# A third PSUM buffer and paced weight loads in a join, and expert slabs requested later, in a two-layer transformer on eight cores

## The diff under test

It does four things. The third join takes three PSUM buffers for its projection in place of two (the first join, which has `values`, keeps two). Its four `late` loads, the first weights of the last feed-forward, are no longer all requested once the join's own weights have landed, but one each after residual tiles 1, 5, 9 and 13. The output projection requests no slab; slabs 0 and 1 are requested at the start of the routing, in place of 1, 2 and 3. Slabs 2 and 3 are requested in `stage_moe`, behind the gathers of the first block's rows.

```diff
@@ stage_join
-            py = [K.ps(es, f"{tag}_py{i}", [128, D]) for i in range(2)]
+            NY = 3 if values is None else 2
+            py = [K.ps(es, f"{tag}_py{i}", [128, D]) for i in range(NY)]
...
-            return py[i % 2] if src is not None else yb[i % 3]
+            return py[i % NY] if src is not None else yb[i % 3]
...
-                    if late:
-                        g.wait_ge(*w_ld(1))
-                    for tile, source, sig in late:
+                    for n, (tile, source, sig) in enumerate(late):
+                        g.wait_ge(*x_done(4 * n + 1))
                         g.dma_start(out=tile, in_=source).then_inc(sig.h, 16)
...
-                        if k >= 2:
-                            t.wait_ge(*x_done(k - 1))
+                        if k >= NY:
+                            t.wait_ge(*x_done(k - NY + 1))
                         for h in range(2):
                             for dt in range(NDT):
-                                mm = t.matmul(py[k % 2][:, h * 512:(h + 1) * 512],
+                                mm = t.matmul(py[k % NY][:, h * 512:(h + 1) * 512],
@@ stage_moe
                 rows_of(0)
+                for part, source, sig in fetch:
+                    g.dma_start(out=part, in_=source).then_inc(sig.h, 16)
                 for j in range(NB):
                     if j + 1 < NB:
                         rows_of(j + 1)
@@ build_fused_program
         stage_wo_rms(K, "B2", attn_o, (wo, wo_ld2), res, WB["ln2"], WB["gate_wT"], hrow, L,
-                     slab(0))
+                     ())
...
         stage_route(K, L, pri, route, w12, slots, w_idx, x_idx,
-                    slab(1) + slab(2) + slab(3))
+                    slab(0) + slab(1))
...
-        stage_moe(K, hrow, WB["w13"], WB["w2"], wsl, wsl_ld, w2_ld, w_idx, x_idx, ys)
+        stage_moe(K, hrow, WB["w13"], WB["w2"], wsl, wsl_ld, w2_ld, w_idx, x_idx, ys, slab(2) + slab(3))
```

More of the change, by code:

```diff
@@ L1181, in stage_route, with stage_moe @@
             K.end(q, n)
-def stage_moe(K, hrow, w13, w2, wsl, w_ld, w2_ld, w_idx, x_idx, ys):
+def stage_moe(K, hrow, w13, w2, wsl, w_ld, w2_ld, w_idx, x_idx, ys, fetch):
     nc = K.nc
```

## The program it belongs to

```
x = x + ln(attention(ln(x)))                       # 16 heads, causal
x = x + ln(moe_block(ln(x)))                       # attention, then 8 experts, top 2
x = x + ln(wkv(ln(x)))                             # recurrent time mixing
x = x + ln(ffn_with_lora(ln(x)))                   # 1024 -> 4096 -> 1024, top 1 of 8 adapters

# in moe_block, after its own attention:
x = x + attn @ wo.T
h = rmsnorm(x); p = softmax(h @ gate_w.T); topw, topi = top_k(p, 2); normalise topw
out += (silu(h @ w1[e].T) * (h @ w3[e].T)) @ w2[e].T * weight_of(token, e)    # for each e
```

## Baseline

| | before |
|---|---|
| median of 3 runs | 3686.39 us (3666.34 to 3745.16) |
| profiled execution, its own time | 3682.7 us |
| its span, slowest core (core 5) | 3681.0 us |
| spans of the 8 cores | 3617.5 to 3681.0 us |
| TensorE busy in the span | 2789.1 us (76%) |
| VectorE, ScalarE, GpSimd busy | 1410.9, 1287.9, 781.6 us |
| mean granted clock of core 5 | 0.882 |
| time to landing, median: w13 part and w2 part of a slab of expert 0 | 28.3 and 35.0 us |
| time to landing of the five weight loads of the first join, in order of issue (wv, wk, wq, cos, sin) | 12.2, 16.6, 30.2, 35.8, 40.1 us |
| third join, 3110 to 3140 us: VectorE and ScalarE busy, DMA share | 18.55 and 18.58 of 30 us, 0.34 |
| third join, 2990 to 3050 us: DMA share | 0.96 and 1.02 |
| output projection, 1165 to 1265 us: DMA share | 0.80 to 0.88 |

### Profiler output for the unedited kernel

The page is one execution under the profiler, slowest core; times in us unless marked ns, Lnnn a source line. Parts: engine busy times, 40 slices in busy tenths (PEclk is TensorE's granted clock), DMA queues, the critical chain, the costliest instruction groups (busy, mean ns, idle before and its releaser), DMA issues. The chain is left out here.

```text
span 3681.0 us, 46656 instructions; the slowest of 8 cores (3617.5 to 3681.0 us)
## 1 busy us (share of the span) xinstructions
PE 2789.1 (76%) x16360; PEld 1463.7 (40%) x16360; DVE 1410.9 (38%) x1695; ACT 1287.9 (35%) x1722; POOL 781.6 (21%) x775
## 2 busy tenths in 40 slices
PE   4999976688786659888969898990056725699998
PEld 2333322322222347566746676760022312344343
DVE  3465555455554511111111111117878844110011
ACT  3467654366564401111101111113644524312221
POOL 1133330244542022111211121213035520000000
PEclk8999988888898879899989999995578868799999
DMA  7100017300002844778593845119311165510011
GB/s 159 27 1 1 1 29 206 115 1 1 1 1 58 249 87 89 146 147 152 107 182 84 161 95 113 36 36 319 137 26 24 20 114 171 120 46 18 29 46 40
DMA packets 83391, 312.43 MB, mean 85 GB/s; under 512 B 26336, under 2 KB 27232, under 8 KB 73056
## 3 DMA queue, kind: packets, MB, share of 16 engines
q0 software_dynamic: 42560, 169.79, 25.7%
q1 hardware_dynamic: 40608, 139.66, 10.7%
HBM read 774.23 MB, written 78.64 MB: 232 GB/s over the span
## 5 line engine op out<-in xcount | busy, mean ns | idle before, releaser
L1277 PE MATMUL M_pg<-M_xT,M_w 128*128 128x256 bf16 x2944 | 377.9, 285 | 122.9 <-DMA M_w<-b_w,B_widx 122.8
L1305 ACT ACTIVATE M_gs<-M_pg 128x512 f32<-128x512 f32 x184 | 109.9, 597 | 895.3 <-PE M_pg L1277 895.3
L1333 DVE TENSOR_TENSOR M_g<-M_gs,M_pg 128x512 bf16<-128x512 f32 x184 | 126.6, 688 | 750.4 <-PE M_pg L1287 750.4
L1277 PEld LDWEIGHTS M_pg<-M_xT,M_w 128*128 128x128 bf16 x2944 | 296.6, 102 | 180.7 <-issue 128.8
L1287 PE MATMUL M_pg<-M_xT,M_w 128*128 128x256 bf16 x2944 | 361.8, 277 | 0.0
L1256 PE MATMUL M_py<-M_w,M_g 128*128 128x512 bf16 x1472 | 332.6, 379 | 0.0
L325 ACT ACTIVATE B_E<-B_pss 128x1024 bf16<-128x1024 f32 (+1 forms) x320 | 276.4, 897 | 146.2 <-PE B_pss L305 144.3
L325 ACT ACTIVATE A_E<-A_pss 128x1024 bf16<-128x1024 f32 (+1 forms) x320 | 274.5, 899 | 112.1 <-PE A_pss L305 110.9
L1287 PEld LDWEIGHTS M_pg<-M_xT,M_w 128*128 128x128 bf16 x2944 | 294.2, 100 | 40.4
L1237 POOL DMA_INDIRECT M_w<-b_w,B_widx x92 | 91.2, 991 | 850.7 <-PE M_py L1256 838.6
L1489 PE MATMUL D_psi<-D_U,D_wi 128*128 128x512 bf16 x1024 | 244.9, 382 | 8.3 <-DMA D_bt<-d_BT 8.3
(11 more groups left out here) (281 smaller groups left out, 4060.9 us busy)
## 6 DMA issues: line engine op xcount, KB each, us to landing
xm<-J_x SPq DMA_DIRECT2D x48, 512.0 KB, 4.6
ys<-M_yo SPq DMA_DIRECT2D x46, 512.0 KB, 4.4
J_x<-xm SPq DMA_DIRECT2D x32, 512.0 KB, 7.1
A_x<-xin SPq DMA_DIRECT2D x16, 512.0 KB, 5.8
J_x<-xin SPq DMA_DIRECT2D x16, 512.0 KB, 6.2
res<-J_u SPq DMA_DIRECT2D x16, 512.0 KB, 4.0
B_r<-res SPq DMA_DIRECT2D x16, 512.0 KB, 6.2
M_w<-b_w POOLq DMA_DIRECT2D x4, 2048.0 KB, 28.3
```

Of the source, the lines that this page charges most:

```text
L1277: mm = t.matmul(pg[2 * m % 3][:, f * BT:(f + 1) * BT], wsl[s][:, dt * 512 + (2 * fp + f) * 128:dt * 512 + (2 * fp + f + 1) * 128], xT[j % ...
L1305: s.activation(out=gs[m % 2][:], in_=pg[2 * m % 3][:], func=AF.Silu).then_inc(sil_done.h, 1)
L1333: v.tensor_tensor(out=gb[n % 2][:, (m % 2) * 512:(m % 2 + 1) * 512], in0=gs[m % 2][:], in1=pg[(2 * m + 1) % 3][:], op=ALU.mult).then_inc(g ...
```

## Forecast, written ahead of the run

TensorE was taken to bound most of the kernel but to wait where the change acts. Terms of -25 us, -12 and +18 gave -19 from 3686, say 3666 us, range 3632 to 3692.

## Timing with the edit

New time over old: 0.9928, so faster.

The changed kernel takes 3654.08 us (median of 9 runs, 3639.4 to 3905.2) beside 3676.48 us for the kernel before on the same chip (9 runs). The ratio is 0.9928, 95% interval 0.9901 to 0.9954, so about 26 us less (17 to 36). The medians and ranges hold every execution, also those in which the cores of one die ran slower; the ratio leaves these out. The kernel before comes out 10 us lower here than the 3686.39 us of its first three runs, from which the prediction counted.

A forecast was written before the change was run, and what follows sets the result against it.

The forecast's parts named there:

- The sum: Whole kernel: -25 us third join, -12 output projection, +18 before the first expert, -19 us from 3686, say 3666.
- Third buffer: Third join: a third PSUM buffer overlaps TensorE's wait, cycle about 5.6 us from 6.77, some 13 tiles, 15 us gained.
- Pacing (the spread late loads): Third join, 19.92 us stall: spread weight loads still need about 46 us of full DMA, so only 10 us credited.
- Output projection: Mixture-of-experts output projection: without slab 0 two early TensorE waits, 8.85 and 3.56 us, should go, 12 us gained.
- Before the first expert: First expert: TensorE needs slab 0's indirect DMA, queued behind slabs 2 and 3, so starts near +86; 18 us lost.
- That the empty DMA would pass the slabs: Fast-side rival before the first expert: indirect DMA passes the slabs, start some 40 us earlier, about 3626 us.
- the join stay bound by its transfers: Slow-side rival, third join: gain only 5 us, and slabs 2 and 3 also delay the next gathers; 3695 us.

## Review

### Why the prediction was right, and where its sizes were off

The change made the kernel 26 us faster (ratio 0.9928, 0.9901 to 0.9954), and nearly all of it is the third join, which fell from 150.0 to 120.4 us (median of the eight cores). It did so because its residual tiles no longer wait behind four weight loads requested at once, and because the third PSUM buffer shortened its cycle from 6.77 to 5.72 us per token tile. The slab moves give nothing: alone they measured 1.0003 (0.9948 to 1.0058), with 17.3 us gained in the output projection and 17.7 lost before the first expert.

- **The sum.** The prediction had 25 us from the join, 12 us from the output projection, 18 us lost before the first expert: -19 us. Measured on the profiled slowest core: 30.0, 17.8 and 20.3 us, -27.5. Every sign was right, each of the three sizes was too small, and the errors cancelled in part. The time forecast, 3666 us, counted from a kernel before of 3686 us; measured beside the changed kernel the same program took 3676 us, so 10 of the 12 us to the measured 3654 are not the sum's.
- **Third buffer.** The prediction took VectorE's 4.2 us of work per tile and its exchanges with ScalarE to give a cycle of 5.6 us in place of 6.77. It is 5.72, and TensorE's wait in it fell from 2.71 to 1.66 us. Alone the buffer shortened the join by 14.4 us (15 predicted), but with the long wait grown to 28.86 us, and on top of the spread loads it gave only 5.9; that 14.4 is so near 15 is in part luck.
- **Pacing (the spread late loads): this step was mis-sized.** The prediction credited only 10 us, on the ground that the spread loads still need 46 us of full DMA. No row shows the 46 us, and the ground was wrong: DMA time that nothing waits for costs the join nothing. With the pacing alone and two buffers the join became 23.7 us shorter, its cycle stayed at 6.77 us throughout, and ScalarE, which had waited 18.14 us for one residual tile, waited for none. Four loads at once hold up the residual tiles that the join waits for; one load at a time, 15.8 to 19.4 us each to landing, fits beside them. Beside the third buffer pacing is worth 15.2 us, and waits of 4.27 and 7.20 us remain, probably because a cycle of 5.72 us leaves less slack, which was not tested. The Trainium skill, "DMA: Bandwidth & Descriptors", section "Issuing engines are not separate DMA queues", says that transfers issued by different engines run on the same 16 DMA engines and interleave. The trace agrees that they share them: the join's residual tiles are requested by SyncE and the weights by GpSimd, together they filled the DMA engines (share 0.96 and 1.02) around the 19.92 us stall, and the residual tile of 512 KB that the stall ended with took 26.3 us to land.
- **Output projection.** The prediction counted TensorE's two waits, 8.85 and 3.56 us, and both went. The stage became 17.8 us shorter on that core. The rest is that the two groups of 16 matmuls behind those waits took 5.15 and 5.30 us and now take 3.6, and that the later tiles came some 2 us faster.
- **Before the first expert.** TensorE waits there not only for the slab itself but also for the signal of an indirect DMA that moves nothing (an empty DMA). The prediction had the row gathers 40 us after the slab requests (43.4 measured) and the first matmul at 86 us (88.6), held by an empty DMA queued behind slabs 2 and 3. With the first block's eight empty DMAs left out and every slab still loaded, the first matmul came 49.7 us after the requests in place of 86.2 (median of the cores), the third slab's first at 72.5 in place of 107.9 (profiled cores), and the kernel took 0.9829 (0.9804 to 0.9854) of the time of the one before: the mechanism is shown. Moving only four of the eight ahead of the loads moved the wait, to 22.49 us at the third slab, and won 13 us. The Trainium skill, same page, section "Two DMAs through the same engine are not ordered", says that in one queue of one DMA engine descriptors start in order. By that rule a signal that moves nothing still waits its turn, and the trace agrees, with 37.27 us of waiting.
- **The rivals.** That the empty DMA would pass the slabs (3626 us) didn't happen: TensorE waited 37.27 us for it. Nor did the join stay bound by its transfers (3695 us): it gained 29.6 us where this rival had 5.

Still open: what holds GpSimd at the end of the routing until its slabs have landed. With two and with three slabs its first gather left 1.2 to 1.3 us after the last of them had landed. It isn't a limit on requests outstanding as such, since in the expert stage it issues six more DMAs behind four slab requests without a pause (1296.13 to 1302.48 us); the end of the block is the likely place, but that wasn't tried. Nor was one slab in the routing with the empty DMAs left out.

### What to carry to other kernels

Before moving a prefetch, look at what stands behind it in the same queue: here a DMA that moves nothing but signals waited for every slab requested ahead of it, and TensorE, which needed its signal, waited 37.27 us. Give prefetches to stages one at a time, in step with the stage's own tiles, and check the DMA share for idle stretches that they could fill; moving a load from one busy stretch to another gained nothing here. When a buffer and paced loads both shorten a stage, measure each alone: here they gave 14.4 and 23.7 us alone but 29.6 together, and the pacing alone (ratio 0.9914) was as good as the whole change to within the intervals.

### What the runs showed of the hardware that was not expected

Paced one at a time, four loads of 2048 KB went beside a join of 6.77 us per tile without lengthening one settled cycle; all at once they stopped it for 18.57 and 19.92 us on the profiled cores of two kernels, and for 28.86 us when it had a third buffer. GpSimd's first instruction after the routing came 31.4, 41.7 and 60.7 us after the requests with one, two and three slabs: about 10 us more for the second, as the routing's own 31 us hide the first slab and part of the second, and 19 us for the third.
